# Cross attention and ternary feed-forward: first tile sums put off, jobs ahead of tile sums, norm weights read behind x, end ordered by tile

## The chip, the cores and the metric

One Trainium2 chip; all 8 of its cores run the same program, each on its own batch element, with no exchange between them. The metric is the device time of the slowest core in microseconds (us), the median of several runs. An engine has its own in-order queue of instructions: PE (TensorE) multiplies into PSUM (8 banks of 128x512 float32), VectorE (DVE), ScalarE (ACT) and GpSimd (POOL) work elementwise, SyncE (SP) issues most DMAs. They wait for each other through semaphores.

## The reference, cut to what matters

Per core: x is 256x256, the context is 1601x128, 16 heads of 128.

```python
x = x + xattn(layernorm(x), ctx)      # then
x = x + ffn(layernorm(x))

def xattn(h, c):                       # rmsnorm over each head's 128 columns
    q = rmsnorm((h @ Wq).reshape(Sq, H, D), gq)
    k = rmsnorm((c @ Wk).reshape(Skv, H, D), gk)
    v = (c @ Wv).reshape(Skv, H, D)
    p = softmax(einsum('qhd,khd->hqk', q, k) / sqrt(D))
    return einsum('hqk,khd->qhd', p, v).reshape(Sq, H * D) @ Wo

def ffn(x):                            # weights rounded to -1, 0, 1; activations to 8 bits
    h = gelu(silu(bitlinear(x, w1, b1)))
    return bitlinear(layer_norm(h, ln_g, ln_b), w2, b2)
```

## The kernel before, in words

**Numbers.** Products that need float32 precision are made of bfloat16 parts: a tensor is split into an upper part (`_hi`, a copy or a view of the upper halves) and the rest (`_lo`, a subtraction), and `product` (line 1059) adds three passes. The splits are most of VectorE's work (`lower`, line 671, recorded as line 672) and some of GpSimd's.

**Attention.** The keys are never normalised: their projection is made only for its squares' sums, per head (jobs `k`, one for each of 13 context tiles t and each of 4 groups g of 4 heads). The roots of those sums (`k_scales`, line 769, ten small steps of VectorE, each waiting for the one before) become scales of the exponentials. For a pair of heads u (8 pairs) q is projected (job `q`), normalised, turned (job `turn`, `turn_q`, line 1116), multiplied by Wk's transpose (job `wk`), and the result, split into `qp_hi` and `qp_lo`, meets the context itself: `scores(n)` (line 1188) for step n = 13u + t, then ScalarE's `exponentials` (line 520), VectorE's split of p (`p_lower`, line 803) and tile sum (`add_up`, line 813, `acc` += p), then PE's `weighted(n)` (line 1202), which multiplies the context tile by p. One tile of 13 (two from u = 4 on) goes through PE in float32 without a split. After a pair: copy of o, its split (`copy_o`, `o_lower`), the sums over the keys (job `den`), the product with Wv Wo (jobs `wvo`, `out`), and `take_out` adds it to x_res.

**What sets the order.** `JOBS` is a list written out by hand. `BEFORE` (lines 67, 68) runs ahead of the steps; `AT[n]` gives the jobs of step n. PE runs `scores(n + 3)`, the jobs of n, `weighted(n)` (lines 1271 to 1278). ScalarE runs the exponentials of n, then its part of the jobs of n - 3. VectorE (lines 1014 to 1035) runs for each n: `p_lower`, `add_up`, every 13 steps `o_lower`, then its part of the jobs of n - 3, then two steps of roots that are under way (`fill`).

```python
                    p_lower(u, t)
                    if t:
                        add_up(u, t)
```

A job's bank in PSUM is free once its last reader is done (`bank_free`): for `turn` that is VectorE's `turn_lower` (line 790, tile qT_lo). Of the key squares most are summed by ScalarE itself, four pieces with an accumulator (line 478); those of `BY_VECTOR` (line 112) are squared in one piece (line 471) and reduced by VectorE (line 750).

**Roots in two parts.** For g = 0 the roots of tiles 0 to 4 (`K_PART`) are made in the front and those of tiles 5 to 12 when tile 12's squares are there, at VectorE's n = 2; the exponentials of tile 5 on wait for the latter (line 526; semaphore `rk_made`). Then comes VectorE's part of job `turn` 1.

**GpSimd's queue** (lines 422 to 444): wq_lo 0, wkT_lo 0, the context split of tiles 0 to 4, the second normalisation of q (`normalise_q(1)`), the split of tiles 5 to 12, wk_lo 1; then, once qT_lo 1 is made, wq_lo 1, wkT_lo 1, wk_lo 2; then for each further group two normalisations and the next group's splits; last the bias b2 on x_res (`bias2`), once the first quantised activations are made. VectorE prepares the context's upper parts (`c_upper`) and the second and third part of the transposed context (`cT_lower(1)`, `cT_lower(2)`), the latter behind job `wk` 0; PE's key products from tile 8 on wait for `cT_lower(2)`.

**Loads.** SyncE issues x first, then Wq, the transposed context, Wk and so on. ScalarE's first two instructions are the loads of gq and gk, spread over all partitions (lines 615, 616); VectorE multiplies them at line 692, ahead of the q norms' roots (`q_scales(0)`).

**The end.** After the last pair: copy of o, split, `out` product, `take_out`, then the feed-forward part on two row tiles t = 0, 1: `ffn_front`, turn, `ffn_up` (PE), `ffn_hidden_in`, tanh (ScalarE), `ffn_silu`, gelu, mean, variance, centring, root (`rsqrt_col`, lines 716 to 723), `ffn_y`, the scale of the 8-bit rounding, rounding (left 512 columns on VectorE, lines 882 and 883, right 512 on ScalarE, lines 600 and 602), turn, `ffn_down` (line 1255), `ffn_out` (line 971), store. PE fills two gaps with idle products (`keep_busy`, `IDLE_WORK`).

## Time and profile before

| | |
|---|---|
| median of 3 runs | 287.38 us (286.49 to 287.89) |
| profiled execution | 285.82 us |
| its span on the slowest core | 283.9 us (cores: 279.8 to 283.9) |
| granted TensorE clock on that core | 0.937 of full |
| busy: PE, VectorE, ScalarE, GpSimd | 84%, 81%, 75%, 12% |

The span runs from a core's first to its last instruction; the execution's time has some 2 us around it. All rows come from that one execution, of core 4 where nothing else is said. In a timeline row stand the start, the length, the engine, the line, the operation, the written and the read tiles, and in brackets the idle time ahead of it and what ended that. "DVEq" is VectorE's sequencer, which sets some semaphores by itself (lines 767 and 775). The granted clock is 1.00 for the higher of TensorE's two levels (2.4 GHz) and 0.50 for the lower.

### The profile page before, as it was taken

The numbers are of one execution on the slowest core, as the hardware profiler recorded it, in microseconds if no ns is written. First come the engines' busy times: TensorE is split into PE (matmuls) and PEld (weight loads), VectorE is DVE, ScalarE is ACT, GpSimd is POOL, SyncE is SP. The second block draws the span as 40 slices with busy tenths as digits, with TensorE's granted clock in tenths as the row PEclk, the third lists the DMA queues.
The fourth block names the chain that finished last, engine by engine and source line by source line (L and its number), as shares of the span: only waits on it lengthen the run. The fifth ranks groups of instructions, "written<-read, shape, count | busy, mean of one in ns | idle before, by whom it ended". The sixth has DMA issues, their size and how long they took to land.

```text
span 283.9 us, 4213 instructions; the slowest of 8 cores (279.8 to 283.9 us)
## 1 busy us (share of the span) xinstructions
PE 239.7 (84%) x1155; PEld 116.0 (41%) x1177; DVE 230.5 (81%) x501; ACT 214.0 (75%) x738; POOL 34.8 (12%) x36
## 2 busy tenths in 40 slices
PE   8287895999889799999799999999999999845025
PEld 2123341444445344544354445456555445411013
DVE  0548999958769964778879888899998989899794
ACT  1149777799976799899967877789899995517553
POOL 2040454300305100002040000030000000020000
PEclk9669997999999999999999999999999999998655
DMA  3889980000000000000000000750000000000001
GB/s 67 214 222 306 327 280 2 0 3 0 0 1 3 0 0 1 2 0 0 5 0 0 0 2 1 235 211 0 0 2 1 0 3 0 0 0 0 0 1 37
DMA packets 5892, 13.69 MB, mean 48 GB/s; under 512 B 429, under 2 KB 2926, under 8 KB 5358
## 3 DMA queue, kind: packets, MB, share of 16 engines
q1 hardware_dynamic: 5582, 13.31, 15.2%
q10 hardware_dynamic: 288, 0.13, 0.3%
q8 instruction: 9, 0.15, 0.2%
q14 instruction: 13, 0.11, 0.1%
HBM read 13.17 MB, written 0.26 MB: 47 GB/s over the span
## 4 chain that ended last, share of the span: by engine, by line
PE 59%; DVE 20%; ACT 8%; issue 5%; DMA 5%; POOL 1%; DVEq 0%; SPq 0%; ACTq 0%; POOLq 0%
PE bank L1063 16%; PE bank L1061 16%; PE bank L1062 15%; DMA wq_all<-in_Wq 5%; DVE acc L824 4%; ACT squares_out L478 3%; PE bank L1215 3%; DVE p_lo L672 3%; ACT p_f L534 2%; PE bank L1141 2%; PE bank L1104 1%; PE bank L1255 1%; PE bank L1101 1%; DVE qT_lo L792 1%; DVE x_res L847 1%
## 5 line engine op out<-in xcount | busy, mean ns | idle before, releaser
L534 ACT ACTIVATE p_f<-bank,guard,rk 128x256 f32<-128x256 f32 (+1 forms) x208 | 107.9, 590 | 25.3 <-PE bank L1063 20.4
L672 DVE TENSOR_TENSOR p_lo<-p_f 128x512 bf16<-128x512 f32 (+1 forms) x92 | 67.8, 738 | 23.2 <-ACT p_f L534 22.7
L824 DVE TENSOR_TENSOR acc<-acc,p_f 128x512 f32<-128x512 f32 (+1 forms) x88 | 66.9, 760 | 1.5 <-ACT p_f L534 0.6
L478 ACT ACTIVATE squares_out<-bank 128x128 bf16<-128x128 f32 x216 | 57.9, 325 | 2.6 <-PE bank L1063 2.5
L478 ACT ACTIVATION_READ_ACCUMULATOR squares_out<-bank 128x1 f32 x216 | 51.2, 259 | 0.0
L1063 PE MATMUL bank<-qp_hi,cT_lo 128*128 128x512 bf16 (+1 forms) x104 | 39.3, 378 | 0.2
L1062 PE MATMUL bank<-qp_lo,cT_hi 128*128 128x512 bf16 (+1 forms) x100 | 38.0, 380 | 0.4
L1061 PE MATMUL bank<-qp_hi,cT_hi 128*128 128x512 bf16 (+1 forms) x97 | 36.9, 380 | 0.9 <-DVE qp_lo L672 0.8
L1063 PE MATMUL bank<-p_f,c_lo 128*128 128x512 bf16 (+1 forms) x91 | 35.5, 390 | 0.1
L1061 PE MATMUL bank<-p_f,c_hi 128*128 128x512 bf16 (+1 forms) x88 | 34.4, 391 | 0.6 <-ACT o_f L450 0.5
L1062 PE MATMUL bank<-p_lo,c_hi 128*128 128x512 bf16 (+1 forms) x91 | 34.6, 380 | 0.3
L1061 PE MATMUL bank<-wk_f,cT_hi 128*128 128x512 bf16 x50 | 19.6, 393 | 7.8 <-DVE qT_lo L792 6.4
L409 POOL TENSOR_TENSOR qf<-qf,rq 128x512 f32<-128x512 f32 x7 | 9.8, 1410 | 95.6 <-DVEq L767 95.6
L1062 PE MATMUL bank<-wk_lo,cT_hi 128*128 128x512 bf16 x52 | 19.9, 382 | 0.9 <-ACT squares_out L478 0.8
L1063 PE MATMUL bank<-wk_f,cT_lo 128*128 128x512 bf16 x51 | 20.0, 392 | 0.0
L1062 PEld LDWEIGHTS bank<-qp_lo,cT_hi 128*128 128x128 bf16 (+1 forms) x104 | 10.1, 97 | 15.6 <-issue 3.9
L1061 PEld LDWEIGHTS bank<-qp_hi,cT_hi 128*128 128x128 bf16 (+1 forms) x104 | 10.2, 98 | 15.1 <-issue 2.9
L1063 PEld LDWEIGHTS bank<-qp_hi,cT_lo 128*128 128x128 bf16 (+1 forms) x104 | 10.2, 98 | 12.5 <-issue 0.3
L847 DVE SCALAR_TENSOR_TENSOR x_res<-bank,rec,x_res 128x256 f32<-128x256 f32 x32 | 13.9, 475 | 1.0 <-PE bank L1063 0.8
L1063 PEld LDWEIGHTS bank<-p_f,c_lo 128*128 128x128 bf16 (+1 forms) x92 | 8.8, 96 | 12.1 <-issue 0.3
L1061 PEld LDWEIGHTS bank<-p_f,c_hi 128*128 128x128 bf16 (+1 forms) x92 | 9.0, 97 | 9.8 <-ACT o_f L450 1.4
L1062 PEld LDWEIGHTS bank<-p_lo,c_hi 128*128 128x128 bf16 (+1 forms) x92 | 9.0, 98 | 9.1 <-issue 0.6
(185 smaller groups left out, 369.9 us busy)
## 6 DMA issues: line engine op xcount, KB each, us to landing
wq_all<-in_Wq SPq DMA_DIRECT2D x4, 512.0 KB, 15.9
wo_f<-in_Wo SPq DMA_DIRECT2D x1, 2048.0 KB, 16.9
wk_f<-in_Wk SPq DMA_DIRECT2D x4, 256.0 KB, 11.9
wvT<-in_WvT SPq DMA_DIRECT2D x1, 1024.0 KB, 13.2
wq_all<-in_w1T SPq DMA_DIRECT2D x1, 1024.0 KB, 7.4
wq_all<-in_w2T SPq DMA_DIRECT2D x1, 1024.0 KB, 10.2
ctx_f<-in_ctx SPq DMA_DIRECT2D x1, 768.0 KB
wkT_f<-in_WkT SPq DMA_DIRECT2D x1, 768.0 KB, 10.1
```

The source lines that it names most:

```text
L409: pool.tensor_tensor(q4, q4, r4, ALU.mult).then_inc(q_normed, 1)
L478: ins = act.activation(squares_out[:, n % 2, h], src[:, h], ACT.Square, accum_out=sums[:, j:j + 1])
L534: e = act.activation(p_f[0:rows, t, q], bank[0:rows, s, q], ACT.Exp, scale=rk[0:rows, g, at + j:at + j + 1], bias=guard[0:rows, 1:2])
L672: dve.tensor_tensor(dst, src, hi, ALU.subtract).then_inc(made, 1)
L792: dve.scalar_tensor_tensor(out=qT_lo[:, i % 2, :], in0=bank[:, bank_at(j), :], scalar=g_col[:, 0:1], in1=qT_hi[:, i % 2, :], op0=ALU.mult, ...
L824: dve.tensor_tensor(acc[0:rows, u % 2, :], a, p_f[0:rows, t, :], ALU.add).then_inc(added, 1)
L847: ins = dve.scalar_tensor_tensor(out=x_res[:, c % QT, :], in0=bank[:, bank_at(i), j * DIM:(j + 1) * DIM], scalar=rec[:, u % 2, c:c + 1], i ...
L1061: pe.matmul(dst, a_hi, b_hi, start=start, stop=False)
L1062: pe.matmul(dst, a_hi, b_lo, start=False, stop=False)
L1063: return pe.matmul(dst, a_lo, b_hi, start=False, stop=stop)
L1141: last = pe.matmul(dst[:, a * DIM:(a + 1) * DIM], wvT[:, h * C:(h + 1) * C], wo_f[:, h, :], start=True, stop=True)
L1215: last = pe.matmul(dst, ctx_f[0:rows, t, :], p_f[0:rows, t, :], start=start, stop=stop)
```

## The change

The sums of the first pair's tiles start at step 5 (`ADD_FROM`), two a step, until they have caught up at step 9. In every step VectorE's jobs come ahead of the tile sum. Job `turn` 0 moves behind the fifth key product, and six of the ten root steps of the first part are issued between it and `qp_lower`, four behind. The context is split at tile 6 instead of 5 (`C_CUT`), its second upper part made at step 5. Two key squares (tiles 10 and 12) go from VectorE to ScalarE's accumulator. GpSimd's order changes: the normalisation waits for the first roots and goes first; wkT_lo 1, wq_lo 1 and the second context split follow qT_lo 1; wk_lo 2 comes behind group 1's normalisations; the bias waits for tile 0's variance. ScalarE's loads of gq and gk wait for x. At the end the last o is copied and split in two halves, tanh, silu and gelu go tile by tile, ScalarE rounds all of tile 0 and three of eight chunks of tile 1 (`Q_CUT`).

```diff
-IDLE_WORK = {("q", 0, 0): 2, ("turn", 0, 0): 2, ("scores", 0, 0): 3}
+IDLE_WORK = {("q", 0, 0): 2, ("turn", 0, 0): 3, ("scores", 0, 0): 1}
+C_CUT = 6
+ADD_FROM = 5
 SQ_RING = 4
...
 early_k = 8
-BEFORE = [("x", 0, 0), ("x", 1, 0), ("q", 0, 0), ("q", 1, 0)] + [("k", t, g) for t, g in k_all[:4]]
-BEFORE += [("turn", 0, 0)] + [("k", t, g) for t, g in k_all[4:6]] + [("wk", 0, 0)] + [("k", t, g) for t, g in k_all[6:early_k]]
+BEFORE = [("x", 0, 0), ("x", 1, 0), ("q", 0, 0), ("q", 1, 0)] + [("k", t, g) for t, g in k_all[:5]]
+BEFORE += [("turn", 0, 0)] + [("k", t, g) for t, g in k_all[5:6]] + [("wk", 0, 0)] + [("k", t, g) for t, g in k_all[6:early_k]]
 AT = {n: [] for n in range(-LAG, STEPS)}
...
 SQUARES = [j for j in JOBS if j[0] in "kq"]
-BY_VECTOR = [j for j in SQUARES if j in [("k", t, 0) for t in (1, 4, 6, 8, 10, 12)]]
+BY_VECTOR = [j for j in SQUARES if j in [("k", t, 0) for t in (1, 4, 6, 8)]]
...
+    Q_CUT = (0, 5)
...
-            pool.wait_ge(f_q1_made[t], 1)
+            pool.wait_ge(f_varied[0], 1)
             if t == 0:
...
         wkT_lower(0)
-        split_ctx(0, 0, K_PART)
         pool.wait_ge(rk_made, 1)
         normalise_q(1)
-        split_ctx(1, K_PART, NT)
+        split_ctx(0, 0, C_CUT)
         wk_lower(1)
         pool.wait_ge(qT_lo_made, 2)
+        wkT_lower(1)
         wq_lower(1)
-        wkT_lower(1)
-        wk_lower(2)
+        split_ctx(1, C_CUT, NT)
         for g in range(1, G4):
...
             normalise_q(2 * g + 1)
+            if g == 1:
+                wk_lower(2)
             if g + 1 < G4:
...
                 act.wait_ge(out_done, 2 * (u - 1))
-            copy(o_f[:, u % 2, :], bank[:, BANK_O, :]).then_inc(o_copied, 1)
+            for q in (slice(0, SQ), slice(SQ, W)) if u == LAST else (slice(0, W),):
+                copy(o_f[:, u % 2, q], bank[:, BANK_O, q]).then_inc(o_copied, 1)
...
+            a = Q_CUT[t] * P
             act.wait_ge(f_scale_made[t], 1)
-            act.activation(f_a[:, t, W:], f_b[:, t, W:], ACT.Identity, scale=f_f2[:, t:t + 1], bias=round_up[:, 0:1]).then_inc(f_scaled[t], 1)
+            act.activation(f_a[:, t, a:], f_b[:, t, a:], ACT.Identity, scale=f_f2[:, t:t + 1], bias=round_up[:, 0:1]).then_inc(f_scaled[t], 1)
             act.wait_ge(f_scaled[t], 1)
-            act.activation(f_q2[:, t, W:], f_a[:, t, W:], ACT.Identity, bias=round_down[:, 0:1]).then_inc(f_q2b_made[t], 1)
+            act.activation(f_q2[:, t, a:], f_a[:, t, a:], ACT.Identity, bias=round_down[:, 0:1]).then_inc(f_q2b_made[t], 1)
...
+        act.wait_ge(ld["x"], 16)
         act.dma_start(g_rows[:, 0, :], gq.partition_broadcast(P)).then_inc(ld["g"], 16)
...
             q1_turned(t)
-        for t in range(QT):
-            for c in range(FH):
-                tanh(t, c)
-        for t in range(QT):
-            gelu(t)
-            variance(t)
+        for c in range(FH):
+            tanh(0, c)
+        gelu(0)
+        for c in range(FH):
+            tanh(1, c)
+        variance(0)
+        gelu(1)
+        variance(1)
         y_squares(0)
         quantise_right(0)
+        q2_turned(0)
         y_squares(1)
-        q2_turned(0)
         quantise_right(1)
...
         def o_lower(u):
-            dve.wait_ge(o_copied, u + 1)
-            lower(o_lo[:, u % 2, :], o_f[:, u % 2, :], o_hi[:, u % 2, :], o_split)
+            for i, q in enumerate((slice(0, SQ), slice(SQ, W)) if u == LAST else (slice(0, W),)):
+                dve.wait_ge(o_copied, u + 1 + i)
+                lower(o_lo[:, u % 2, q], o_f[:, u % 2, q], o_hi[:, u % 2, q], o_split)
...
             dve.sem_inc(f_scale_made[t], 1)
-            for ins in quantise(f_q2[:, t, 0:W], f_b[:, t, 0:W], f_a[:, t, 0:W], f_f2[:, col]):
-                if ins is not None:
-                    ins.then_inc(f_q2_made[t], 1)
-                yield
+            a = Q_CUT[t] * P
+            if a:
+                for ins in quantise(f_q2[:, t, 0:a], f_b[:, t, 0:a], f_a[:, t, 0:a], f_f2[:, col]):
+                    if ins is not None:
+                        ins.then_inc(f_q2_made[t], 1)
+                    yield
...
                 normalise_first()
-            elif JOBS[i] == ("k", 3, 0):
+            elif JOBS[i] == ("k", 1, 0):
                 cT_lower(1)
-            elif JOBS[i] == ("k", K_PART - 1, 0):
-                whole(k_scales(0, K_PART, 0))
+            elif JOBS[i] == ("turn", 0, 0):
+                early = k_scales(0, K_PART, 0)
+                for _ in range(6):
+                    next(early)
             elif JOBS[i] == ("wk", 0, 0):
+                whole(early)
                 cT_lower(2)
-                c_upper(0, K_PART)
-        c_upper(K_PART, NT)
+                c_upper(0, C_CUT)
...
+        def adds_at(n):
+            if n < ADD_FROM or n >= STEPS:
+                return []
+            if n < 2 * ADD_FROM - 1:
+                return [(0, w) for w in (2 * (n - ADD_FROM) + 1, 2 * (n - ADD_FROM) + 2)]
+            return [(n // NT, n % NT)] if n % NT else []
...
                 p_lower(u, t)
-                if t:
-                    add_up(u, t)
-                if t == NT - 1:
-                    acc_lower(u)
+            if n == ADD_FROM:
+                c_upper(C_CUT, NT)
             if n >= O_AT and (n - O_AT) % NT == 0:
...
                 i += 1
+            for v, w in adds_at(n):
+                add_up(v, w)
+                if w == NT - 1:
+                    acc_lower(v)
             for _ in range(2):
...
                 ffn_hidden_in(t, c)
-        for t in range(QT):
-            for c in range(FH):
-                ffn_silu(t, c)
-        whole(ffn_mean(0))
+            if t == 0:
+                for c in range(FH):
+                    ffn_silu(0, c)
+        mean = ffn_mean(0)
+        next(mean)
+        ffn_silu(1, 0)
+        whole(mean)
+        ffn_silu(1, 1)
         whole(ffn_centre(0))
...
         def through_wvo(i, u, s):
-            pe.wait_ge(o_split, u + 1)
+            pe.wait_ge(o_split, u + 1 + (s if u == LAST else 0))
             pe.wait_ge(wvo_lo_made, u + 1)
...
                 pe.wait_ge(o_copied, u)
-            if u == 0 and t in (0, K_PART):
+            if u == 0 and t in (0, C_CUT):
                 pe.wait_ge(c_split, 1 if t == 0 else 2)
...
                 j, c = k // (FC // 2), k % (FC // 2)
-                if c == 0:
-                    pe.wait_ge((f_q2_made, f_q2b_made)[j][t], 1)
+                if k == 0 and Q_CUT[t]:
+                    pe.wait_ge(f_q2_made[t], 1)
+                if k == Q_CUT[t]:
+                    pe.wait_ge(f_q2b_made[t], 1)
                 at = c * P
```

## Rows read from the trace of the kernel before

**Rows 1.** Page, chain of work that ended last: its shares of the span by engine.
```profile
PE 59%; DVE 20%; ACT 8%; issue 5%; DMA 5%; POOL 1%; DVEq 0%; SPq 0%; ACTq 0%; POOLq 0%
```
**Rows 2.** Cores: span and mean granted clock of the fastest and the slowest.
```profile
core 1: 279.8 us, clock 0.947
...
core 4: 283.9 us, clock 0.937
```
**Rows 3.** Timelines of VectorE on core 1, then core 4: first multiplication of q.
```profile
20.14 0.69 DVE L784 TENSOR_TENSOR qf<-qf,rq 128x512 f32<-128x512 f32 x1 [0.22 <-DVEq L767]
...
24.05 0.69 DVE L784 TENSOR_TENSOR qf<-qf,rq 128x512 f32<-128x512 f32 x1 [0.22 <-DVEq L767]
```
**Rows 4.** Waits from 30 to 60 us: us in total, times, longest.
```profile
ACT p_f L534 <- DVEq L775: 3.7, 1, 3.7
PE bank L1061 <- DVE qT_lo L792: 3.4, 1, 3.4
```
**Rows 5.** PE by windows of 1 us: length, busy, granted clock, DMA.
```profile
47.00:48.00 1.00, 1.00 (x4) 0.50 0.00 0
```
**Rows 6.** Waits from 60 to 245 us.
```profile
PE bank L1061 <- DVE qT_lo L792: 3.0, 3, 1.5
```
**Rows 7.** Timeline of the end, from 246 us.
```profile
246.14 0.69 DVE L672 TENSOR_TENSOR o_lo<-o_f 128x512 bf16<-128x512 f32 x1 [0.42 <-ACT o_f L450]
...
269.75 0.49 DVE L882 TENSOR_SCALAR p_f<-p_f,f_f 128x512 f32<-128x512 f32 x1
...
276.12 1.87 PE L1255 MATMUL bank<-wT,wk_lo 128*128 128x256 bf16 x8 [4.20 <-ACT wk_lo L450]
...
281.17 0.48 DVE L971 SCALAR_TENSOR_TENSOR xln<-bank,f_s,x_res 128x256 f32<-128x256 f32 x1 [0.63 <-PE bank L1255]
```
**Rows 8.** Single lines: duration in ns min/median/max, first and last start, shapes.
```profile
L824 DVE TENSOR_TENSOR acc<-acc,p_f x88: 675/684/2382, 40.9 to 244.3; 128x512 f32<-128x512 f32 x80, 65x512 f32<-65x512 f32 x8
...
L399 POOL TENSOR_TENSOR wkT_lo<-wkT_f x4: 1038/1482/1484, 18.6 to 147.1; 128x512 bf16<-128x512 f32 x4
...
L413 POOL TENSOR_TENSOR c_lo<-ctx_f,c_hi x2: 1400/1991/2582, 32.4 to 35.2; 128x640 bf16<-128x640 f32 x1, 128x1024 bf16<-128x1024 f32 x1
...
L721 DVE SCALAR_TENSOR_TENSOR f_h<-f_z,f_nv x6: 211/218/682, 253.5 to 279.4; 128x1 f32<-128x1 f32 x6
```
**Rows 9.** Timeline of VectorE, 18 to 50 us.
```profile
18.42 0.28 DVE L692 TENSOR_TENSOR g_rows<-g_rows 128x128 f32<-128x128 f32 x1
...
29.96 0.69 DVE L672 TENSOR_TENSOR qp_lo<-bank,qp_hi 128x512 bf16<-128x512 f32 x1
...
31.09 0.82 DVE L672 TENSOR_TENSOR cT_lo<-wT,cT_hi 128x640 bf16<-128x640 f32 x1
...
42.28 0.18 DVE L773 TENSOR_SCALAR n2k<-n2k 128x32 f32<-128x32 f32 x1
...
45.83 0.74 DVE L792 SCALAR_TENSOR_TENSOR qT_lo<-bank,g_col,qT_hi 128x512 bf16<-128x512 f32 x1
```
**Rows 10.** Timeline of ScalarE, 28 to 72 us.
```profile
32.88 0.60 ACT L471 ACTIVATE sq<-bank 128x512 f32<-128x512 f32 x1 [0.21 <-PE bank L1063]
33.55 0.28 ACT L478 ACTIVATE squares_out<-bank 128x128 bf16<-128x128 f32 x1
...
34.56 1.04 ACT L534 ACTIVATE p_f<-bank,guard,rk 128x256 f32<-128x256 f32 x2
...
37.83 0.69 ACT L471 ACTIVATE sq<-bank 128x512 f32<-128x512 f32 x1
```
**Rows 11.** Timeline of VectorE, 62 to 97 us.
```profile
92.62 1.52 DVE L824 TENSOR_TENSOR acc<-acc,p_f 128x512 f32<-128x512 f32 x1
```
**Rows 12.** DMA queue (packets, MB, share), then issues (KB, us to landing).
```profile
q10 hardware_dynamic: 288, 0.13, 0.3%
...
x_res<-in_x SPq DMA_DIRECT2D x1, 256.0 KB, 7.5
...
b_bc<-in_b SPq DMA_DIRECT2D x1, 128.0 KB, 18.5
```

## The prediction

> **What bounds the kernel now.** I began with the chain of waits: over the whole span PE holds 59%, VectorE 20% and ScalarE 8% [rows 1], so PE is the bound but VectorE stands on a fifth of the path. Then the cores: the fastest takes 279.8 us, the slowest 283.9 [rows 2]. The fastest multiplies its first q by the norms at 20.14 us, the slowest at 24.05 [rows 3]: 3.9 us late at the start, 4.1 us late at the end. So what is won early is kept to the end, and the slowest core (core 4, which all times below are of) is the one to follow. Next, the waits from 30 to 60 us [rows 4]: PE stands once for 3.4 us, until VectorE has split the second turned q, and ScalarE once for 3.7 us, until VectorE has sent off the second key roots (their semaphore is set at line 775). After that pause the granted clock is at the lower of its levels: [rows 5] shows one of three windows (47 to 50) at 0.50 to 0.52. Half speed over some 3.4 us costs another 1.7 us. From 60 to 245 us PE waits for VectorE's split of a turned q only three times, 3.0 us in all [rows 6]; its other waits there are under 1 us each. From 246 us on the program is one chain, each engine waiting for the other, to the last product taken at 281.17 us [rows 7].
>
> **The front (jobs, first sums, second roots, GpSimd's order).** One fact first: VectorE and GpSimd hold each other up. A tile sum takes 0.68 us as a rule and 2.38 at worst; wkT_lo on GpSimd takes 1.04 alone and 1.48 beside VectorE [rows 8]. Now in order of time.
>
> First qp split: on VectorE today qT_lo, then k4's reduction, then ten root steps, then qp_lo at 29.96 [rows 9]. After: the reduction goes ahead of qT_lo, and four of the ten steps fall behind qp_lo. Ten steps of the second batch, from 42.28 until qT_lo at 45.83 less one split and one sum (0.69 and 0.68), take 2.2 us, so 0.22 each: qp_lo comes 0.87 earlier at most. I take 0.8, at 29.1.
>
> Third ctxT split: it ends at 31.09 + 0.82 = 31.91 today, 1.26 after qp_lo ends (29.96 + 0.69 = 30.65). After, four steps come between (0.87), and GpSimd's first normalisation, released by the same roots, falls in the same place. No row shows the two together; the bounds are 0 (both VectorE operations go first) and 1.48, the value 1.04, a 512-column GpSimd operation alone [rows 8]. 29.1 + 0.69 + 0.87 + 1.26 + 1.04 = 33.0: the next key products, and with them ScalarE, start 1.1 us **later** than now. The Trainium skill (SBUF — State Buffer, Who interferes with whom) says that a VectorE instruction with two SBUF inputs and a GpSimd instruction that reads SBUF exclude each other for the whole instruction; the 2.38 above agrees, and by it a full operation is paid here; without it the sum would be 1.0 us better.
>
> Second roots: ScalarE works from k8's square at 32.88 to k12's at 37.83 + 0.69 = 38.52 [rows 10]. Two of those squares (k10, k12) go over to four accumulating pieces: 1.01 (from 33.55 to 34.56) instead of 0.67 (32.88 to 33.55), so 0.7 more. After: 32.88 + 1.1 + 5.64 + 0.7 = 40.3 us. Two reductions and the two tile sums that now stand ahead of the roots are gone from VectorE's queue, so the roots can begin there: 2.2 more, 42.5. Today they end at 44.5: 2.0 us earlier for ScalarE's waiting exponentials. Behind them one split (0.69) and qT_lo (0.74) instead of split, sum and qT_lo: 43.9 against 45.83 + 0.74 = 46.57, so PE goes on 2.6 us earlier. If its wait shrinks to next to nothing the clock stays up too: + 1.7, together 4.3. Against that stands a new pause of PE: after the first scores (29.8 + 0.7) it waits for the third ctxT split until 33.0, 2.5 us. That is shorter than the 3.4 that are followed by the lower level, and no row tells what it does; if the clock falls there, 1.7 goes again. I count half, and 0.45 for the sums (next): 4.3 - 0.85 - 0.45 = **3.0**; ends 1.0 and 4.0.
>
> The eight sums of the first pair fall due two at a time in steps 5 to 8, each step's split of p ahead of them. With 8 x 0.68 = 5.4 us of sums and GpSimd's operations in the same steps, VectorE's lead over PE there shrinks to nearly nothing: 0.45 for that; without any lead it is the whole 5.4. GpSimd's wkT_lo (1.04), wq_lo and the second ctx split (2.58 for eight tiles, now seven) all start behind qT_lo at 43.9 and end some 6.5 to 7 us later, around 51; PE wants the split for tile 6, by my count at 51 to 52. This is tight; a miss of 1 to 2 us is in the lower end above. wk_lo(2) moves behind two normalisations and is first read 15 steps later: nothing.
>
> **The middle (jobs ahead of the tile sums).** At the three waits of 3.0 us [rows 6] a tile sum runs directly ahead of the qT_lo waited for; the middle one began at 92.62 and was held to 1.52 by GpSimd [rows 11], the others took the usual 0.68 [rows 8]. Nothing waits for a tile sum soon: the exponentials that overwrite its input come 13 steps later. 0.6 + 1.2 + 0.6 = **2.4**; ends 0 (ScalarE is the next late one) and 3.0.
>
> **The norm weights.** Their 288 packets are 0.3% of 16 engines over the span, 0.85 us [rows 12]. Read behind x, they leave x earlier and wq, for which core 4 waits, later by at most that. I take 0, ends -0.85 and +0.7. ScalarE stands until x is there, with nothing behind it that could start without x but its table load. GpSimd's bias addition is with the end.
>
> **The end.** The last o in two halves: VectorE's split of 0.69 waits for the whole copy [rows 7]; with halves the first product starts after half of each, 0.6 earlier at best, and the second half stays ahead of PE. I take 0.5; ends 0.2 and 0.6. GpSimd's bias addition leaves the stretch where it stops VectorE's one-column chain (line 721 takes 0.682 there, 0.218 as a rule [rows 8]) and goes beside the first variance, where VectorE waits for the second gelu anyway: 0.4, ends -0.3 and 0.9. Tanh, gelu and silu in tile order change no amount of work. Tile 0 quantised by ScalarE alone: VectorE drops two passes of some 0.49 and goes straight to tile 1's root, 0.95 earlier; ScalarE takes about 0.9 longer over tile 0, which falls in its idle time. Tile 0's down product, which today keeps PE from 276.12 for 1.87 us while tile 1 is ready to be turned, runs before tile 1's quantising ends: some 0.5 more. Tile 1's right part shrinks from four chunks to three, 0.15. Sum 0.4 + 0.95 + 0.5 + 0.15 = **2.0**; ends 0.8 and 2.6.
>
> **Sum.** 3.0 + 2.4 + 0 + 0.5 + 2.0 = 7.9 us. The profiled execution took 285.82 us (283.9 of span and 1.9 around it) and lies 1.56 under the median of three, 287.38: 277.9 against its own time, 279.5 against the median, which I forecast. All good ends add up to 10.9 us (276.5), all bad ones to 1.15 (286.2).
>
> **Rivals.** A: *the front gives nothing.* The new pause of PE drops the clock (1.7) and the late second ctx split holds PE at tile 6 (1 to 2 us); 7.9 - 3.0 = 4.9, 282.5 us. For it: GpSimd is moved right behind the first roots, ahead of the ctxT split. Against: the 3.4 us pause is really removed. B: *the middle gives nothing,* because ScalarE is late at the same places: 7.9 - 2.4 = 5.5, 281.9 us. For it: ScalarE's squares are a releaser in the same stretch. Against: for the waits in question the trace names VectorE alone, and the largest sits behind a blocked sum. C, on the other side: *the norm weights come late.* VectorE's product of both stands in its queue ahead of the q norms. x lands 7.5 us after its issue; issued behind it, at some 9 us, they would land at 27.5 if they took as long as the broadcast bias does today in SyncE's queue (18.5) [rows 12]. That product starts at 18.42 today [rows 9]; I allow 2 us for it and its followers, and the q roots begin ten steps ahead of 24.05, at 21.8: 1.4 us of room, 7.7 us late. With 1.7 us of lost clock and the front's own gain gone: 287.38 - 4.9 + 7.7 + 1.7 = 291.9 us. It decides from a landing at 19.8 us on, and the whole turns slower from about 23 us. Against it: today they go through a queue of their own and are not last to land. The Trainium skill (DMA: Bandwidth & Descriptors, Queues, rings and completion order) says that each DMA engine goes round between the queues that have work, a packet at a time. By it they don't stand behind SyncE's backlog and the sum stays 279.5; by the bias' row it is 292. D: *the deferred sums only move the stall,* held by GpSimd in steps 5 to 8, so that p splits come late: 7.9 - 5.4 = 2.5, 284.9 us.
>
> **How the numbers follow.** Forecast 0.58, A 0.16, B 0.1, D 0.08, C 0.05, no change for a cause not seen 0.03. The range takes in the forecast's spread with A and B and leaves C, D and the worst ends out: 276.5 to 283.5. A measurement of this kernel can tell about 0.5% (1.4 us) from no change. Faster by more: the forecast, A, B and D, 0.92, less 0.02 for ends that add up badly: 0.9. Within: 0.04. Slower: C, 0.06.
>
> **What would show it.** Right: PE's wait for qT_lo near 44 us is gone and the windows there stand at 1.00; VectorE's second roots start near 40.5; between 60 and 245 us PE's waits for qT_lo fall under 1 us; from the start of the last o_lo to the end of the last output row 33 us instead of 35.5. Wrong: windows at 0.50 from 33 us on, a wait of PE for c_lo at its first float32 product (A); the same PE waits with ScalarE as releaser (B); VectorE idle ahead of line 692's product with a DMA as releaser (C); p_lo as PE's releaser from 50 to 60 us (D).

## The result, and the profile after

Before 286.94 us (median of 4 runs, 284.54 to 287.89), changed 275.41 us (4 runs, 275.05 to 275.77): ratio 0.961, 95% interval 0.9548 to 0.9673. The time lies 1.1 us under the range of the prediction. In some executions the cores of one die show a lower granted clock and run several per cent longer, whatever the kernel; the times and ratios here leave these out. The profiled execution took 275.05 us against 285.82; its slowest core is now core 6 with 273.1 us of span, against 283.9 on core 4. The cores after (span and granted clock), slowest and fastest:

```profile
core 2: 269.2 us, clock 0.969
...
core 6: 273.1 us, clock 0.944
```

The span falls apart into stretches. The first differs from core to core; the others repeat within some 0.1 us from core to core and run to run, or take one of a few values, so one profile tells what an edit did to them. All ends are starts of a timeline row on the slowest core (core 4 before, core 6 after; the last two bn_stats are one row):

| stretch | before | after | change | the prediction |
|---|---|---|---|---|
| start to the first multiplication of q | 24.05 | 20.74 | -3.31 | 0 |
| to the split of the second turned q | 21.78 | 20.07 | -1.71 | front, -3.0 |
| to the copy of the last o | 199.68 | 195.55 | -4.13 | rest of the front, and middle -2.4 |
| to the last bn_stats | 4.17 | 3.69 | -0.48 | -0.5 |
| to the last output row | 31.49 | 30.21 | -1.28 | -2.0 |
| sum | 281.17 | 270.26 | -10.91 | -7.9 |

**The start.** DMA issues of core 6 after (KB each, median us from issue to landing), for [rows 12], and VectorE's timeline of the same core, for [rows 3] and [rows 9]:

```profile
x_res<-in_x SPq DMA_DIRECT2D x1, 256.0 KB, 3.1
...
g_rows<-in_gq ACTq DMA_DIRECT2D x1, 64.0 KB, 6.9
g_rows<-in_gk ACTq DMA_DIRECT2D x1, 64.0 KB, 12.0
```
```profile
16.24 0.29 DVE L702 TENSOR_TENSOR g_rows<-g_rows 128x128 f32<-128x128 f32 x1 [1.86 <-DMA g_rows<-in_gk]
...
20.74 0.69 DVE L794 TENSOR_TENSOR qf<-qf,rq 128x512 f32<-128x512 f32 x1 [0.22 <-DVEq L777]
...
26.33 0.69 DVE L682 TENSOR_TENSOR qp_lo<-bank,qp_hi 128x512 bf16<-128x512 f32 x1 [1.04 <-ACT qp_hi L455]
...
27.95 1.31 DVE L689 CAST cT_hi<-wT 128x640 bf16<-128x640 f32 x1 [0.21 <-DVE rk L721]
29.30 0.83 DVE L682 TENSOR_TENSOR cT_lo<-wT,cT_hi 128x640 bf16<-128x640 f32 x1
...
37.86 0.18 DVE L783 TENSOR_SCALAR n2k<-n2k 128x32 f32<-128x32 f32 x1 [0.34 <-ACT squares_out L483]
...
40.81 0.74 DVE L802 SCALAR_TENSOR_TENSOR qT_lo<-bank,g_col,qT_hi 128x512 bf16<-128x512 f32 x1
```

x lands 3.1 us after its issue (2.8 to 3.6 on the eight cores) where it took 7.5 (5.9 to 7.6). The weights take 6.9 and 12.0 us, and VectorE now stands for them: 1.86 us here, 0.51 to 4.03 on the other cores. From their product to the root that the first multiplication of q waits for, VectorE has no pause on seven of the eight cores, so the weights set this start. The second roots no longer follow on VectorE's own work: they wait for ScalarE's squares. PE's wait for the second turned q, 3.4 us in [rows 4], is nearly gone (waits from 30 to 60 us), and its windows from 28 to 46 us stand at a granted clock of 1.00:

```profile
PE bank L1091 <- DVE qT_lo L802: 0.2, 1, 0.2
```

**The middle.** Waits from 50 to 236 us on core 6 (us in total, times, longest), for [rows 6]. PE's three waits for a turned q's split (3.0 us) are gone from its row; the weight loader's (PEld) are 1.8 us, from 4.4 before.

```profile
PEld bank L1091 <- DVE qT_lo L802: 1.8, 3, 0.6
...
PE bank L1091 <- ACT squares_out L483: 1.4, 2, 0.8
```

**The end.** Timelines of VectorE, then PE on core 6, then PE on core 2, for [rows 7]:

```profile
236.78 0.76 DVE L682 TENSOR_TENSOR o_lo<-o_f 128x256 bf16<-128x256 f32 x2 [0.21 <-ACT o_f L455]
...
253.62 0.73 DVE L941 TENSOR_TENSOR f_nm<-f_sum 128x1 f32<-128x1 f32 x1 [0.36 <-ACT p_f L589]
...
270.26 0.48 DVE L984 SCALAR_TENSOR_TENSOR xln<-bank,f_s,x_res 128x256 f32<-128x256 f32 x1 [1.06 <-PE bank L1287]
...
266.92 1.01 PE L1276 MATMUL bank<-identb,f_q 128*128 128x128 bf16 x8 [1.24 <-DVE f_q L894]
268.29 1.86 PE L1287 MATMUL bank<-wT,wk_lo 128*128 128x256 bf16 x8 [0.35 <-ACT wk_lo L455]
...
264.15 0.61 PE L1276 MATMUL bank<-identb,f_q 128*128 128x128 bf16 x8 [1.23 <-DVE f_q L894]
265.31 1.03 PE L1287 MATMUL bank<-wT,wk_lo 128*128 128x256 bf16 x8 [0.56 <-ACT wk_lo L455]
```

Two things are to be seen: GpSimd's bias addition holds the one-column operation at 253.62 for 0.73 us where 0.15 is usual; and tile 1's turn and down product take 1.01 and 1.86 us on core 6, whose granted clock is 0.50 there, against 0.61 and 1.03 on core 2 at 1.00. From that comes a spread of 1.2 us between cores.

### The profile page after: what moved, and what is told of

The parts are those of the page before. It is cut to its first block, busy times and chain, and to the rows that moved or that the text cites. A ratio compares the mean times of both kernels' runs of the same rounds, so it can differ in the third digit from the quotient of the medians.

```text
span 273.1 us, 4245 instructions; the slowest of 8 cores (269.2 to 273.1 us)
## 1 busy us (share of the span) xinstructions
PE 239.2 (88%) x1176; PEld 115.8 (42%) x1176; DVE 226.8 (83%) x498; ACT 215.4 (79%) x753; POOL 34.8 (13%) x36
## 4 chain that ended last, share of the span: by engine, by line
PE 59%; DVE 19%; ACT 10%; DMA 6%; issue 5%; DVEq 0%; ACTq 0%
PE bank L1091 17%; PE bank L1093 16%; PE bank L1092 16%; ACT squares_out L483 5%; DMA g_rows<-in_gk 4%; PE bank L1245 3%; ACT p_f L539 3%; DVE acc L834 2%; PE bank L1171 2%; DVE p_lo L682 2%; DVE qT_lo L802 1%; DVE x_res L858 1%; DMA x_res<-in_x 1%; DVE p_f L926 1%; DVE p_f L959 1%
## 5 line engine op out<-in xcount | busy, mean ns | idle before, releaser
L539 ACT ACTIVATE p_f<-bank,guard,rk 128x256 f32<-128x256 f32 (+1 forms) x208 | 108.7, 598 | 18.9 <-PE bank L1093 17.4
L682 DVE TENSOR_TENSOR p_lo<-p_f 128x512 bf16<-128x512 f32 (+1 forms) x92 | 69.2, 754 | 17.7 <-ACT p_f L539 17.4
L834 DVE TENSOR_TENSOR acc<-acc,p_f 128x512 f32<-128x512 f32 (+1 forms) x88 | 65.1, 740 | 1.7 <-ACT p_f L539 0.7
L483 ACT ACTIVATE squares_out<-bank 128x128 bf16<-128x128 f32 x224 | 60.8, 338 | 1.4 <-PE bank L1093 1.3
L483 ACT ACTIVATION_READ_ACCUMULATOR squares_out<-bank 128x1 f32 x224 | 54.3, 271 | 0.0
L1092 PE MATMUL bank<-qp_lo,cT_hi 128*128 128x512 bf16 (+1 forms) x104 | 39.3, 378 | 0.0
L1091 PE MATMUL bank<-qp_hi,cT_hi 128*128 128x512 bf16 (+1 forms) x104 | 39.3, 377 | 0.0
L1091 PE MATMUL bank<-p_f,c_hi 128*128 128x512 bf16 (+1 forms) x92 | 35.7, 388 | 0.5 <-ACT o_f L455 0.5
L1091 PE MATMUL bank<-wk_f,cT_hi 128*128 128x512 bf16 x52 | 20.7, 398 | 4.7 <-issue 2.3
L1276 PE MATMUL bank<-identb,f_q 128*128 128x128 bf16 x16 | 2.0, 308 | 13.0 <-ACT f_q L609 11.8
## 6 DMA issues: line engine op xcount, KB each, us to landing
wo_f<-in_Wo SPq DMA_DIRECT2D x1, 2048.0 KB, 18.9
```

What stands on the lines that cost most here:

```text
L483: ins = act.activation(squares_out[:, n % 2, h], src[:, h], ACT.Square, accum_out=sums[:, j:j + 1])
L539: e = act.activation(p_f[0:rows, t, q], bank[0:rows, s, q], ACT.Exp, scale=rk[0:rows, g, at + j:at + j + 1], bias=guard[0:rows, 1:2])
L682: dve.tensor_tensor(dst, src, hi, ALU.subtract).then_inc(made, 1)
L834: dve.tensor_tensor(acc[0:rows, u % 2, :], a, p_f[0:rows, t, :], ALU.add).then_inc(added, 1)
L1091: pe.matmul(dst, a_hi, b_hi, start=start, stop=False)
L1092: pe.matmul(dst, a_hi, b_lo, start=False, stop=False)
```

## The experiments

Line numbers in these rows are each kernel's own. "The stretch of q" below is the one from the first multiplication of q to the split of the second turned q, 20.1 us on core 6 of the changed kernel. It is 19.4 on core 2, where the granted clock stays at 1.00, and 19.9 to 20.1 on the others, where it stands at 0.50 in a part of it (24 to 27 us on core 6).

**1. The wait for x alone** in the kernel before, and **2. the changed kernel without it:**

```diff
+            act.wait_ge(ld["x"], 16)
             act.dma_start(g_rows[:, 0, :], gq.partition_broadcast(P))
```

> The kernel before with one line more: ScalarE waits for x ahead of issuing the two norm weights. Theory (x lands early because the 256 small packets of the norm weights no longer go beside it): x lands within 3.6 us of its issue on every core (5.9 to 7.6 before), the first q multiply of the slowest core comes near 20.7 us instead of 24, and the time falls by about 3.3 us, ratio 0.989. Rival (the wait gains nothing, the early start of the changed kernel has another source): x lands as before, ratio 1.000. Rival (the weights now come late and take the gain back): x lands early, but VectorE's product of the weights is waited for past 20 us, ratio 0.997 to 1.005.

Measured: ratio 0.9958 (0.9926 to 0.999). x lands in 2.8 to 3.2 us, and the slowest core multiplies its first q at 21.12. But 2.9 us at the start became 1.2 at the end. VectorE's row on core 1, and PE's windows (length, busy, clock, DMA):

```profile
16.23 0.29 DVE L693 TENSOR_TENSOR g_rows<-g_rows 128x128 f32<-128x128 f32 x1 [3.36 <-DMA g_rows<-in_gk]
```
```profile
17.00:18.00 1.00, 0.00 (x0) 1.00 1.10 300
19.00:20.00 1.00, 0.00 (x0) 0.50 1.04 309
24.00:25.00 1.00, 1.00 (x5) 0.50 1.02 317
26.00:27.00 1.00, 1.00 (x6) 1.00 1.03 352
```

While VectorE waits for the weights PE stands still, the granted clock goes to 0.50, turning the first q takes PE 1.12 us instead of 0.66, and the stretch of q grows from 21.78 to 22.70 on every core. The product of the weights comes at 14.4 to 17.0 us, not past 20. So the third theory holds in part: the weights come late and take some of it back.

> The changed kernel without ScalarE's wait for x, so that the norm weights are read first again, all else as changed. Theory: x lands 6 to 7.6 us after its issue again, the first q multiply of the slowest core is near 24 us, and the time is 275.4 + 3.3 = 278.7 us. Rival (another source): 275.4 us. If the three other parts gave what the prediction's sum says (7.9 us), the time would be 279.5 us.

Measured: 0.9786 (0.9732 to 0.984) to before, 279.0 us; the changed kernel, run again (11), stands at 0.9652 (0.9618 to 0.9687). So the wait is worth 1.3%, some 3.8 us, here (2 to 5.7 by the two intervals). x lands in 5.5 to 7.9 us, the slowest first multiplication is at 24.34; every later stretch is as in the changed kernel, but for 20.7 us in the stretch of q on four cores. On these the granted clock falls behind PE's pause of 2.34 us ahead of the key products from tile 8 on; on three others, with the same pause, it stays at 1.00, and the stretch takes 19.4. PE's windows behind the pause on core 0, then on core 2:

```profile
32.00:33.00 1.00, 1.00 (x3) 0.50 0.97 344
30.00:31.00 1.00, 1.00 (x6) 1.00 0.75 262
```

**3. and 4. Why x is early.** Two loads more, ahead of the wait and first in ScalarE's queue, into a tile that nothing reads; once from 256 addresses, once one row each, 128 times:

```diff
+            for j in range(2):
+                act.dma_start(spare[:, j, :], Wk[:, j * D:(j + 1) * D]).then_inc(ld["spare"], 16)
```
```diff
+            act.dma_start(spare[:, 0, :], gq.partition_broadcast(P)).then_inc(ld["spare"], 16)
+            act.dma_start(spare[:, 1, :], gk.partition_broadcast(P)).then_inc(ld["spare"], 16)
```

> The changed kernel with two loads more, first in ScalarE's queue: 256 packets of 512 B from 256 different addresses (the first 256 columns of Wk) into a tile that nothing reads; the norm weights stay behind x. Theory S (x was held up because one row is fetched 128 times from the same address): x lands within 3.6 us of its issue on all cores, as in the changed kernel, and the time stays near 275.4 us. Theory P (x was held up by 256 small packets ahead of it in the 16 engines, whatever they read): x lands 5.9 to 7.6 us after its issue, as before the change, and the first q multiply of the slowest core is near 24 us.

> The changed kernel with two loads more, first in ScalarE's queue: the two norm weights, each one row of 512 B fetched 128 times, into a tile that nothing reads; the norm weights that are used stay behind x. Theories S and P both: x lands 5.9 to 7.6 us after its issue and the time is near 279 us. Theory Q (not the reading itself but only the place of the used weights in the queue decides): x lands within 3.6 us, 275.4 us.

DMA issues of the slowest core of 3, then of 4:

```profile
x_res<-in_x SPq DMA_DIRECT2D x1, 256.0 KB, 5.0
spare<-in_Wk ACTq DMA_DIRECT2D x2, 64.0 KB, 5.0
```
```profile
x_res<-in_x SPq DMA_DIRECT2D x1, 256.0 KB, 7.6
spare<-in_gq ACTq DMA_DIRECT2D x1, 64.0 KB, 6.3
```

On the eight cores x took 3.2 to 4.1 us in 3 (5.0 on that one core) and 5.4 to 7.6 in 4 (medians 3.5 and 6.4; 3.05 in the changed kernel). As many packets of the same size, and only the repeated rows cost x over 3 us: theory S, for the landing of x. The 256 packets themselves cost half a microsecond. 4 ran at 0.9816 (0.9782 to 0.985); 3 has no comparison of times: its one execution took 277.23 us, above the 275.4 that theory S looked for, and it is read by its profile alone. Why a row read 128 times is slow isn't shown.

**5. The tile sums ahead of the jobs again** (the first pair's stay put off):

```diff
+                if n >= 2 * ADD_FROM - 1:
+                    for v, w in adds_at(n):
+                        add_up(v, w)
...
                 for _ in AT.get(n - LAG, ()):
                     do_job(i)
```

> The changed kernel with the tile sums again ahead of the jobs of their step (the first sums stay put off). Theory (the middle gives 2.4 us since a sum stood ahead of three splits that PE waits for): PE's waits for a turned q's split return between 55 and 240 us, two to three of them with 2 to 3 us in all, and the time is 277 to 278.5 us. Rival (ScalarE is late at the same places, or the middle's gain was made elsewhere): 275.4 us, within 0.5.

Measured: 0.9725 (0.9694 to 0.9757), 0.7% above the changed kernel. From the second turned split to the copy of the last o it takes 198.63 to 198.70 us instead of 195.5, and the waits for a turned q's split from 50 to 236 us are those of before to the digit:

```profile
PEld bank L1097 <- DVE qT_lo L802: 4.4, 3, 1.9
...
PE bank L1097 <- DVE qT_lo L802: 3.0, 3, 1.5
```

So the order alone is worth 3.15 us in this stretch; the 0.7% of the time are 2.1 us.

**6. to 10. The parts of the front.** The first pair's sums at their own steps (6):

```diff
-                if n < 2 * ADD_FROM - 1:
-                    return [(0, w) for w in (2 * (n - ADD_FROM) + 1, 2 * (n - ADD_FROM) + 2)]
```

> The changed kernel with the first pair's tile sums at their own steps again instead of two at a time from step 5 on; they stay behind the jobs of their step. Theory (putting them off clears VectorE's way to the second key roots and to the second turned q): two sums of 0.68 us stand ahead of them again, so the second turned q's split comes 1.0 to 1.4 us later, PE pauses there by as much, and the time is 276.4 to 277.5 us, up to 1.7 us more if the granted clock falls behind the pause. Rival (the sums were not on the path, the gain came from GpSimd's order and the four key tiles given to ScalarE): within 0.5 us of 275.4. Rival (the sums put off cost VectorE's lead in steps 5 to 8): up to 0.5 us faster.

The stretch of q takes 20.8 us on most cores, 0.7 more where the first theory had 1.0 to 1.4, and the next one 0.1 more; the ratio, 0.9662 (0.9629 to 0.9695), can't be told from the changed kernel's. One core had its weights 15.5 us after issue and its first multiplication at 23.91: a late landing as in rival C does occur.

Key tiles 10 and 12 reduced by VectorE again (7):

```diff
-    BY_VECTOR = [... (1, 4, 6, 8)]
+    BY_VECTOR = [... (1, 4, 6, 8, 10, 12)]
```

> The changed kernel with key tiles 10 and 12 summed by VectorE's reductions again instead of by ScalarE's accumulating squares. Theory (VectorE sets the second key roots): two reductions of 0.68 us stand ahead of the roots, from the first q multiply to the second turned split 20.7 to 21.4 us instead of 20.1, the time 0.7 to 1.4 us longer. Rival (ScalarE sets them, and its squares are 0.7 us shorter this way): 19.4 to 20.1 us.

19.85 to 19.96 us: nothing lost, the rival holds (profile alone). GpSimd's first ctx split ahead of its normalisation (8), then the first roots whole (9):

```diff
+            split_ctx(0, 0, C_CUT)
             pool.wait_ge(rk_made, 1)
             normalise_q(1)
-            split_ctx(0, 0, C_CUT)
```
```diff
-                    early = k_scales(0, K_PART, 0)
-                    for _ in range(6):
-                        next(early)
+                    whole(k_scales(0, K_PART, 0))
```

> The changed kernel with GpSimd's first ctx split ahead of its wait for the first key roots and of its normalisation of heads 2 and 3, as before the change. Read by the stretch from the first q multiply to the second turned split (20.1 us in the changed kernel, 19.4 where the clock stays up). Theory (the normalisation right behind the roots lets the second pair be turned early, which is the rest of the front's gain): 20.6 to 21.1. Rival (nothing waits for it that early, and it blocks VectorE's cast for the third ctxT split by 0.8 us): 19.3 to 20.1.

> The changed kernel with all ten steps of the first key roots ahead of the split of the first qp, instead of six ahead and four behind. The prediction's size: that split, the third ctxT split and all key products behind come 0.8 us later, and the stretch from the first q multiply to the second turned split takes 20.9 us. Rival (VectorE stands idle for 1.0 us at this point until ScalarE has made qp_hi, so that the four steps fit in): 20.1 us, within 0.1, or 0.1 to 0.3 less since the roots and GpSimd's normalisation come earlier.

Measured: 19.05 to 19.31 us in 8, 18.46 to 19.30 in 9; means of the eight cores 19.2 and 18.9, in the changed kernel 20.0. Both edits of the change lose, 0.8 and 1.1 us: the rivals hold, and by more than was expected. The ratios, 0.9624 (0.957 to 0.9678) and 0.9591 (0.9545 to 0.9637), point the same way, but their intervals overlap that of the changed kernel. Rows of VectorE, one of 8, then two of 9:

```profile
28.74 0.49 DVE L689 CAST cT_hi<-wT 128x640 bf16<-128x640 f32 x1 [0.21 <-DVE rk L721]
```
```profile
26.41 0.69 DVE L682 TENSOR_TENSOR qp_lo<-bank,qp_hi 128x512 bf16<-128x512 f32 x1 [0.20 <-ACT qp_hi L455]
27.02 0.72 DVE L689 CAST cT_hi<-wT 128x640 bf16<-128x640 f32 x1
```

In 8 the cast takes 0.49 us, where GpSimd's normalisation held it to 1.31. In 9 the roots fill the 1.04 us that VectorE stood idle ahead of qp_lo; behind it nothing is left of them. But the cast takes 0.72 us there: GpSimd's normalisation is released earlier and runs for the most part beside qp_lo. So 0.6 of the 1.6 us by which 9 brings the third ctxT split forward is the gain of 8 over again. The second ctx part at once (10):

```diff
+            c_upper(C_CUT, NT)
...
-                if n == ADD_FROM:
-                    c_upper(C_CUT, NT)
```

VectorE's cast stands behind the first part again, as before the change, and GpSimd's second split behind its first.

> The changed kernel with the second part of ctx cast and split at once again: VectorE's cast of seven tiles behind the first, ahead of the steps, and GpSimd's split of them right behind the first split. Read by the stretch from the first q multiply to the second turned split (20.1 us in the changed kernel). Theory (in the kernel before, the cast of 1.52 us and VectorE's splits and first sum beside GpSimd's long split, 1.53, 2.02 and 1.52 us instead of 0.68, kept VectorE late; putting the second part off is what the front gained): 21.5 to 23.1. Rival (VectorE waits for ScalarE's exponentials and squares there, 2.3 us in one place, so that this time is hidden): 20.1 to 20.8.

20.1 us on six cores, 19.4 on two, ratio 0.9619 (0.9561 to 0.9677): my theory fell, putting it off gains nothing in this stretch, and the next one is 0.57 us *shorter* with it undone (194.92 for 195.5). VectorE's row on core 6 says why:

```profile
37.07 0.18 DVE L783 TENSOR_SCALAR n2k<-n2k 128x32 f32<-128x32 f32 x1 [0.34 <-ACT squares_out L483]
```

With 1.69 us of cast put back VectorE still waits for ScalarE there, as in the changed kernel; in the kernel before, a tile sum and a reduction ran right up to the roots.

**11. to 13.** The changed kernel once more (11), for the comparison on one chip:

> The changed kernel itself once more, on the chip of the three runs below, so that these are compared with it on one chip, and so that its start is seen a second time. Expected: ratio to the kernel before 0.955 to 0.967; x lands within 3.6 us on all cores; VectorE waits 0.5 to 4 us for the norm weights on most cores; from the first q multiply to the second turned split 19.4 to 20.2 us, from there to the last copy of o 195.5.

0.9652 (0.9618 to 0.9687), 275.15 us, its stretches as in the first profile. The bias additions back at the first quantisation (12: the wait for f_varied[0] becomes one for f_q1_made[t]), and both tiles quantised half and half (13: Q_CUT = (4, 4)):

> The changed kernel with GpSimd's bias additions released by the first quantisation again, as before the change. Read by the stretch from the start of the last o_lo to the end of the span (34.9 to 36.3 us by core in the changed kernel, median 35.9). Theory (the bias addition only changed the chain that it stops: 0.4 us less at VectorE's one-column chain, but 0.7 us more where it now holds the first sum of the second mean): 0 to 0.4 us shorter. The prediction's term: 0.4 us longer. Rival (it stops nothing in either place): the same within 0.1.

From the last bn_stats to the last output row it takes 29.83 to 29.85 us on all cores, 0.36 less than on core 6 of the changed kernel (profile alone). The operation of 253.62 above is back at 0.16 (core 7):

```profile
253.30 0.16 DVE L941 TENSOR_TENSOR f_nm<-f_sum 128x1 f32<-128x1 f32 x1 [0.36 <-ACT p_f L589]
```

The two operations ahead of the up products pay 0.2 instead: the expectation's first theory. But this is the gain on core 6. In the changed kernel VectorE reads the first up product 5.5 to 6.05 us behind the bn_stats, by core (6.05 on core 6); in 12, held by the bias addition, 6.3 on all. Where it does so by 5.7, a core of the changed kernel takes 29.65 to 29.82 us with the last products at 0.50 (29.65 on four cores of 11), so there the move costs nothing. By the expectation's own measure, from o_lo to the end of the span, 12 takes 35.8 us on most cores, against the median of 35.9.

> The changed kernel with both tiles quantised half by VectorE and half by ScalarE again, as before the change; the orders of tanh, gelu and variance and the bias stay changed. Read by the stretch from the last bn_stats to the last output row (30.2 us where the clock is at 0.50 to the end). The prediction's sizes (0.95 for tile 0 by ScalarE alone, 0.5 for its down product, 0.15 for the smaller right part): 31.8 us. Rival (ScalarE's longer path to tile 0 takes half of it back): 30.7 to 31.2. Rival (nothing gained): 30.2.

30.26 to 30.80 us; from VectorE's centring of tile 0 to the last output row 19.06 to 19.08 on seven cores, against 18.47 on core 6 of the changed kernel: the uneven cut is worth 0.6 at the low clock, where I had 1.1 (0.95 and 0.15), or 1.6 with the 0.5 of the down product, as the expectation has it. Its first rival, half taken back, comes nearest. The ratio, 0.9662 (0.9618 to 0.9706), can't be told from the changed kernel's.

**14. to 16. Better versions.** The weights as single rows, spread by TensorE (14):

```diff
-            act.wait_ge(ld["x"], 16)
-            act.dma_start(g_rows[:, 0, :], gq.partition_broadcast(P))
+            act.dma_start(g_rows[:, 0, :], gq.partition_broadcast(1))
...
+                    pe.matmul(bank[:, 6, 0:P], ones[0:1, :], g_rows[:, 0, :], start=True, stop=True)
+                    pe.matmul(bank[:, 6, P:P + 1], g_rows[:, 0, :], ones[0:1, 0:1], start=True, stop=True)
```

> A version meant to beat both: each norm weight is loaded as one row into one partition (2 packets for 256), at the start and without a wait; VectorE multiplies the two rows behind the normalisation of x, TensorE spreads the product over all partitions by two products with a row of ones (one as a row for the guard, one as the column), and VectorE's reduction and copy read these. Theory (the landing of the norm weights holds VectorE 0.5 to 4 us on every core of the changed kernel, and 256 packets hold x): x lands within 3.6 us, no core waits for the weights, the first q multiply comes 1.0 to 2.0 us earlier than in the changed kernel (slowest core near 19.3 us), the granted clock stays at 1.00 there, and the time is 273 to 274.3 us. Rival (wq or the squares of q on ScalarE are as late as the weights): 275.4 us within 0.5.

First multiplication at 16.31 to 17.96 us on all cores, x in 2.7 to 3.3. The granted clock does not stay at 1.00 as expected: it falls to 0.50 in the stretch of q on five cores, though none waits for the weights; on three of them ahead of PE's pause. The stretch to the copy of the last o takes 195.8 us, 0.3 more. But the time, 0.9628 (0.9601 to 0.9656), can't be told from the changed kernel's. Its profiled execution took 272.27 us, four others 274.4 to 275.3. What holds those back no profile shows; the next run has a candidate.

> The version with the norm weights as single rows, and two edits at its end: GpSimd's bias additions are released by the first mean instead of the first variance, and TensorE does twelve products of zeros from the moment tile 0's normed values are there, ahead of turning them. Theory 1 (where the last products of the changed kernel run at a granted clock of 0.50 the stretch from the last bn_stats to the last output row takes 30.2 us, where the clock came up 28.95): the clock stands at 1.00 at tile 1's turn on all cores and the stretch takes 28.4 to 28.9 us. Rival 1 (the pauses between tile 0 and tile 1 let it fall again): 29.7 to 30.1. Start: first q multiply 16.3 to 18 us on all cores. Time: 1.5 to 3.5 us under the changed kernel of the same chip, ratio to before 0.950 to 0.958. Rival 2 (the early start is not kept, or the unprofiled executions wait for wq instead): within 0.5 us of the changed kernel but for the end's 1.2.

0.9582 (0.9542 to 0.9622). Two cores got their first wq late, first products at 11.22 and 10.34, and multiplied q at 20.43 and 19.62, the others by 17.78. The products of zeros failed: tile 0's down product runs at the higher clock on all cores, 1.03 us, but tile 1's takes 1.45 to 1.87 again, and the end 29.36 to 29.91 us, on average as in 11. So both rivals hold in part. Last, 14 with 8, 9, and the bias additions released by the first mean (16):

> The version with the norm weights as single rows, and the three edits that lost undone or moved: the first ctx split ahead of GpSimd's normalisation, the first key roots whole, the bias additions released by the first mean. If the parts add up: first q multiply 16.3 to 18 us (up to 20.4 on a core whose wq is late), from there to the second turned split 17.6 to 18.6 us, from the last bn_stats to the last output row 29.5 to 29.9; time 2.5 to 4 us under the changed kernel's 275.2, ratio to before 0.949 to 0.956. Rival (the two losing edits overlap: both delay the same cast, and only the larger is won back; and wq sets the start of the slowest core): 18.3 to 19.3, ratio 0.956 to 0.961.

0.9513 (0.9474 to 0.9553), 270.76 us: faster than both kernels. Rows of VectorE on its slowest core (core 7, 268.2 us of span, clock 0.960):

```profile
17.86 0.69 DVE L790 TENSOR_TENSOR qf<-qf,rq 128x512 f32<-128x512 f32 x1 [0.22 <-DVEq L773]
...
24.03 0.48 DVE L688 CAST cT_hi<-wT 128x640 bf16<-128x640 f32 x1
...
36.04 0.74 DVE L798 SCALAR_TENSOR_TENSOR qT_lo<-bank,g_col,qT_hi 128x512 bf16<-128x512 f32 x1
...
247.72 1.75 DVE L942 SCALAR_TENSOR_TENSOR p_f<-p_f,f_nm,wk_f 128x1024 f32<-128x1024 f32 x1
```

The stretch of q takes 18.3 us (mean of the cores) where 14 takes 20.0: 1.6 of the 0.8 and 1.1 are won back together. The end takes 29.5 to 30.1, not the 29.5 to 29.9 expected: released by the first mean, the bias addition holds VectorE's first centring, 1.75 us instead of 1.28.

## Why the prediction was right or wrong

**The norm weights: wrong, and this step alone takes the time out of the range (275.4 + 3.3 lies inside).** "I take 0, ends -0.85 and +0.7": I bounded what the weights cost x by the time that their own packets took. The row that spoke against it was there: x's landing of 7.5 us in [rows 12] was never set against its bytes. Measured, x comes 4 us earlier (medians 7.1 and 3.05), the slowest core's first multiplication 3.3, and taking the wait out costs 3.8 us (2); in the kernel before, the wait alone is worth 1.2 (1). Their price is not their bytes but the repeated reading of one row (3, 4).

**Rival C** had its mechanism right and its size wrong: the weights land up to 12.8 us after issue in the changed kernel's profile and VectorE waits for them on all eight cores, by 0.5 to 4 us; they stay under the 19.8 us from which I let it decide. But that bound was reckoned with x at its old landing. With x early they set the first multiplication of q all the same, and run 14, where nothing waits for them, has it 2.7 us earlier in the mean of the cores: the 3.3 are what is left behind their delay. The Trainium skill (DMA: Bandwidth & Descriptors, Queues, rings and completion order) says that an engine takes turns between its queues packet by packet. The weights' landing, ahead of the 18.5 us of the bias in one queue, agrees with that. But by turns alone runs 3 and 4 would have held x alike, and they did not: the measurement decides.

**The front:** predicted 3.0, measured 1.71 + 0.98 = 2.7, 0.98 being what the third stretch gained beyond the order of the sums (4.13 - 3.15). The size came out near, in part by luck: the working did not. Splitting the first roots, which I gave 0.8 of gain, loses 1.1 (9): the idle time ahead of qp_lo covers the steps that it moves, and a part of the 1.1 is the cast's. GpSimd's normalisation in front of the cast costs 0.8 on the row (0.49 to 1.31) and on the stretch (8), for which I had taken 1.04. The Trainium skill (SBUF — State Buffer, Who interferes with whom) says that casts too can take the ports that VectorE shares with GpSimd, and that whichever comes first keeps them for a whole instruction. The cast's 1.31 beside GpSimd and 0.49 without it agree. The third ctxT split ends 9.4 us behind the first multiplication of q, 7.9 before: 1.5 later, for the 1.1 that I wrote. So the second roots start 17.1 us behind the first multiplication of q, where I forecast 16.45 (40.5 - 24.05). The sums put off give 0.7; the key tiles and the ctx part each give nothing when undone alone, since ScalarE's squares, not VectorE, now release the second roots. Which of the edits would have been enough was not tried. PE's new pause, forecast at 2.5 us, is 1.3 to 2.3 on the eight cores and dropped the clock on none (on core 6 it stands at 1.00 from 28 us on). To count half for that was fair: in run 2, behind 2.34 us, it dropped on four cores and stayed on three, for 1.25 us (20.7 against 19.4) where I had 1.7. The fall at 24 to 27 us on core 6 was not in the sum at all; it costs 0.65 (20.1 against 19.4), and stands behind the pause that the weights made, though run 14 shows such a fall on three cores without that pause.

**The middle:** mechanism right, size low: 0.6 + 1.2 + 0.6 where the three waits, 3.0 us, went whole: 3.15 us by run 5. The upper end, 3.0, was nearly the answer. Rival B falls with it. Of D the third stretch shows 0.57 us, and that by the ctx part put off to step 5 (10); the sums put off cost nothing there (6).

**The o halves:** 0.48 for 0.5.

**The end:** 1.28 for 2.0; from the start of the last o_lo to the end of the last output row 33.96 us where I looked for 33. The bias addition, for which I wrote 0.4 of gain, costs 0.36 on core 6, for it holds the first operation of the second mean, which VectorE reaches sooner now (12). Without it the stretch gains 1.64 there, against my 1.6 for the rest; but the cut is 0.6 of that (13) where I had 0.95 and 0.15, so the orders gave about 1.0, not 0.5. That remainder was not tried alone.

Together: 3.3 + 2.7 + 3.15 + 0.48 + 1.28 = 10.9, where the prediction has 7.9; 3.3 of it is the step at 0, 0.75 the middle; the end gives 0.7 back and the front 0.3.

## What to carry to other kernels

Price a load that goes first by what the others gain when it is gone: set each early landing against its bytes, and treat a small row read into all partitions as a suspect; one row and a product with ones does the same (14), though its time there can't be told from the changed kernel's. An engine that waits idle just ahead of an instruction makes "move it ahead" free and "move it behind" a loss, so look for the bracketed idle time before splitting a chain. Judge a part by undoing it alone and by adding it up with others: two edits of the front here lose 0.8 and 1.1 us inside a stretch that became 1.7 shorter, and two others show nothing when undone alone.

## What the runs showed of the hardware

- 256 packets of 512 B held the landing of a 256 KB load up from 3.05 to 6.4 us when they read two rows 128 times each, and to 3.5 us (medians of eight cores) when they read 256 different addresses (3, 4).
- A pause of PE of four microseconds (from 16.3 to 20.7 us on core 1 in run 1) was followed by a granted clock of 0.50 until past 25 us, with PE busy in most of it.
- Behind the same pause of PE, 2.34 us, the granted clock fell to 0.50 on four cores and stayed at 1.00 on three (2).
- The same last products take 2.9 us at one level and 1.6 at the other. The change did not settle which a core gets, and zeros ahead of tile 0's did not keep tile 1's down product at the higher one (15).
